# Graph network stack on one core: half of the edge keys through broadcast DMAs, and whole-head operations on the turned probabilities

### What does this kernel compute?

```python
def _build_mask(edge_index, edge_type, edge_type_weights, dtype):
    mask = jnp.full((N, N), -jnp.inf, dtype=dtype)
    mask = mask.at[src, dst].set(w[edge_type - 1])
    ...
q2 = (q @ wiq.T + biq).reshape(N, H, D).transpose(1, 0, 2)      # k2, v2 alike; H = 16, D = 64
scores = jnp.einsum('hnd,hmd->hnm', q2, k2) * scale + mask[None]
attn = jax.nn.softmax(scores, axis=-1)
out = jnp.einsum('hnm,hmd->hnd', attn, v2)
x = x + out @ wo.T + bo                                        # layer 1: attention
...
x = x + gcn(gcn(h))                                            # layer 2: sums over edges
x = x + sage(sage(h))                                          # layer 3: means over edges
W = jnp.zeros((OUTDIM, INDIM)).at[row, col].add(nnz_weight)    # layer 4: sparse weight, 384 columns hit
x = x + h @ W.T + bias
```

### What does the change do?

The kernel after does two things.

**Edge keys.** POOL writes the 6144 keys once to a list in HBM (`key_list`). Two DMAs read the keys of three steps each back, replicated to all 128 partitions (768 KB each), into `tmp`, which is free at that time. They are issued ahead of POOL's adds g = 3 and g = 6. The steps 0 to 5 work as before. For the steps 6 to 11 PE's `keys` is gone and `find_same` reads `tmp` in SBUF. Their sums lie in bank 6 or 7 by pairs of steps, and `fill_rows` takes two steps at a time, eight columns wide.

**Attention.** `probs_hi` and `probs_lo` handle the three blocks of a head in one operation of 3 x 384 columns each, where there were one of 768 and one of 384.

```diff
+    CHUNK = 3
+    U_PAIR = 2
+    U_FAN = U_DUPS // 2
...
+        def sums_of(u, units):
+            c = u % U_PAIR * 4 * GU if u >= U_FAN else 0
+            bank = 6 + (u // U_PAIR % 2 if u >= U_FAN else u % 2)
+            return ps[:, bank, c:c + 4 * GU * units]
...
+            eng.wait_ge(ids_flat, 1)
+            eng.dma_start(key_list[:].rearrange("(g p) -> g p", p=P), stage[:, 4 * P:5 * P]).then_inc(keys_out, 16)
+
+            def fan_keys(c):
+                k0 = (U_FAN + c * CHUNK) * BANK
+                eng.wait_ge(keys_out, 16)
+                eng.wait_ge(t_up, KT)
+                eng.dma_start(key_rows[c], key_list[k0:k0 + CHUNK * BANK].partition_broadcast(P)).then_inc(keys_in[c], 16)
 
             for g in range(G):
                 c, turn = g % CHAINS, g // CHAINS
-                eng.wait_ge(rows_up, g // GU + 1)
+                u = g // GU
+                eng.wait_ge(rows_up, u + 1 if u < U_FAN else U_FAN + (u - U_FAN) // U_PAIR + 1)
+                if g in (CHAINS, 2 * CHAINS):
+                    fan_keys(g // CHAINS - 1)
...
             def probs_hi(h):
-                for j, n in ((0, 2), (2, 1)):
+                for j, n in ((0, NT),):
                     eng.wait_ge(pt_up, h * NT + j + n)
                     k = h % 2 * NT + j
                     eng.activation(b_t[0][:, k:k + n, :], ps[:, 4 + j:4 + j + n, 0:N], ACT.Copy).then_inc(pt_hi, n)
...
             def find_same(u):
-                eng.wait_ge(keys_up, u + 1)
+                if u < U_FAN:
+                    eng.wait_ge(keys_up, u + 1)
+                    keys = ps[:, 6 + u % 2, :]
+                else:
+                    n = u - U_FAN
+                    eng.wait_ge(keys_in[n // CHUNK], 16)
+                    eng.wait_ge(shares_up, u - 1)
+                    keys = key_rows[n // CHUNK][:, n % CHUNK * BANK:(n % CHUNK + 1) * BANK]
...
             def probs_lo(h):
-                for j, n in ((0, 2), (2, 1)):
+                for j, n in ((0, NT),):
                     eng.wait_ge(pt_hi, h * NT + j + n)
...
-                        if 2 <= u < U_DUPS + 2:
-                            fill_rows(u - 2)
+                        if 2 <= u < U_FAN + 2:
+                            fill_rows(u - 2, 1)
+                        elif U_FAN + 2 < u < U_DUPS + 2 and u % U_PAIR:
+                            fill_rows(u - 3, U_PAIR)
...
             def shares_of(u):
+                if u >= U_FAN and u % U_PAIR == 0:
+                    eng.wait_ge(rows_up, max(U_FAN, U_FAN + (u - U_FAN) // U_PAIR - 1))
                 eng.wait_ge(keys_read, GU * (u + 1))
...
-                        if 1 <= u <= U_DUPS:
+                        if 1 <= u <= U_FAN:
                             keys(u - 1)
```

More of the change, by code:

```diff
@@ L93, in gnn_stack @@
         alike = sb("alike", [P, G])
-        last_of = sb("last_of", [P, GU])
-        moved = sb("moved", [P, GU])
+        last_of = sb("last_of", [P, U_PAIR * GU])
+        moved = sb("moved", [P, U_PAIR * GU])
         w_left = sb("w_left", [P, G])
@@ L128, in gnn_stack @@
         heads_out = [tmp[:, (2 * NT + j) * N:(2 * NT + j + 1) * N] for j in range(2)]
+        key_list = nc.dram_tensor("key_list", [E], F32, kind="Internal")
+        key_rows = [tmp[:, c * CHUNK * BANK:(c + 1) * CHUNK * BANK] for c in range(2)]
+        assert U_DUPS - U_FAN == CHUNK * len(key_rows) and U_FAN % U_PAIR == 0
+        def sums_of(u, units):
+            c = u % U_PAIR * 4 * GU if u >= U_FAN else 0
+            bank = 6 + (u // U_PAIR % 2 if u >= U_FAN else u % 2)
+            return ps[:, bank, c:c + 4 * GU * units]
         code = [wedge[:, 2, P + j * G:P + (j + 1) * G] for j in range(2)]
@@ L243, in gnn_stack @@
         keys_up = sem("keys_up")
+        keys_out = sem("keys_out")
+        keys_in = [sem(f"keys_in{c}") for c in range(2)]
         keys_read = sem("keys_read")
@@ L977, in find_same, with fill_rows @@
                     eng.wait_ge(small_read, 2)
-                eng.wait_ge(keys_up, u + 1)
+                if u < U_FAN:
[6 more added lines that the diff above has]
+                    keys = key_rows[n // CHUNK][:, n % CHUNK * BANK:(n % CHUNK + 1) * BANK]
                 for j in range(GU):
                     g = GU * u + j
-                    eng.scalar_tensor_tensor(same_key[:, u % 2, j, :], ps[:, 6 + u % 2, j * P:(j + 1) * P],
+                    eng.scalar_tensor_tensor(same_key[:, u % 2, j, :], keys[:, j * P:(j + 1) * P],
                                              idx[:, 4, g:g + 1], onward[:, :], ALU.is_equal, ALU.mult,
                                              accum_out=alike[:, g:g + 1]).then_inc(keys_read, 1)
[L985 to L989, removed]
+            def fill_rows(u, units):
+                g4 = slice(GU * u, GU * (u + units))
+                w = slice(0, GU * units)
+                eng.wait_ge(keys_read, GU * (u + units))
+                link(eng.tensor_scalar(last_of[:, w], alike[:, g4], 1.0, None, ALU.is_equal))
+                link(eng.scalar_tensor_tensor(moved[:, w], idx[:, 4, g4], outside[:, 0:1], last_of[:, w], ALU.subtract,
                                               ALU.mult))
-                eng.tensor_scalar(place[:, g4], moved[:, :], outside[:, 0:1], None, ALU.add)
-                eng.wait_ge(shares_up, u + 1)
-                sums = ps[:, 6 + u % 2, 0:4 * GU].rearrange("p (g a) -> p g a", a=4)
+                eng.tensor_scalar(place[:, g4], moved[:, w], outside[:, 0:1], None, ALU.add)
+                eng.wait_ge(shares_up, u + units)
+                sums = sums_of(u, units).rearrange("p (g a) -> p g a", a=4)
                 eng.tensor_copy(rows[:, g4, 1], sums[:, :, 0])
@@ L1386, in shares_of @@
                     eng.wait_ge(codes_up, 1)
+                if u >= U_FAN and u % U_PAIR == 0:
+                    eng.wait_ge(rows_up, max(U_FAN, U_FAN + (u - U_FAN) // U_PAIR - 1))
                 eng.wait_ge(keys_read, GU * (u + 1))
                 for j in range(GU):
-                    mm = eng.matmul(ps[:, 6 + u % 2, 4 * j:4 * j + 4], same_key[:, u % 2, j, :],
+                    mm = eng.matmul(sums_of(u, 1)[:, 4 * j:4 * j + 4], same_key[:, u % 2, j, :],
                                     shares[:, GU * u + j, :], start=True, stop=True)
```

### Where does the old version spend its time?

How to read it: one execution, slowest core, us unless ns; L and a number is a source line. 1 busy time by engine, 2 the same in 40 slices (tenths; PEclk the granted TensorE clock), 3 DMA queues, 4 the chain that set the end, 5 groups by cost and what they waited for, 6 DMA issues and landing times.

```text
span 604.5 us, 9478 instructions
## 1 busy us (share of the span) xinstructions
PE 583.7 (97%) x3486; PEld 540.2 (89%) x3486; DVE 407.0 (67%) x758; ACT 271.3 (45%) x452; POOL 220.6 (36%) x253
## 2 busy tenths in 40 slices
PE   3999999999999999999999999999989999999996
PEld 2899999999999997778999999888779999888785
DVE  6999996676688668998878643433795333525455
ACT  4433225333354449997245545322364333424211
POOL 5957888875859925666001000000010000000013
PEclk9999999999999999999999999999999999999999
DMA  9996657679985793002546454534163334553002
GB/s 228 318 332 130 124 113 132 124 171 238 250 173 154 118 158 54 2 2 36 122 115 113 111 158 134 172 106 137 36 104 101 110 111 132 165 177 113 1 23 82
DMA packets 109228, 78.24 MB, mean 129 GB/s; under 512 B 46713, under 2 KB 101860, under 8 KB 109184
## 3 DMA queue, kind: packets, MB, share of 16 engines
q1 hardware_dynamic: 95872, 62.21, 38.4%
q0 software_dynamic: 13104, 15.42, 14.7%
q10 hardware_dynamic: 208, 0.03, 0.0%
HBM read 70.68 MB, written 6.96 MB: 128 GB/s over the span
## 4 chain that ended last, share of the span: by engine, by line
PE 83%; DVE 8%; ACT 5%; issue 2%; DMA 1%; SPq 0%; DVEq 0%; ACTq 0%
PE ps L1335 24%; PE ps L1337 24%; PE ps L1336 24%; PE ps L1428 3%; ACT b_hi L735 2%; DVE b_lo L1039 2%; PE ps L1614 1%; PE ps L1629 1%; DMA x_sb<-in_x_dram 1%; DVE stats L910 1%; PE ps L1379 1%; PE ps L1684 1%; DVE x_sb L1215 1%; ACT tmp L728 1%; DVE b_lo L1206 1%
## 5 line engine op out<-in xcount | busy, mean ns | idle before, releaser
L1335 PE MATMUL ps<-a_hi,ring_hi 128*128 128x384 f32 (+1 forms) x320 | 107.4, 336 | 0.5 <-DVE a_lo L953 0.5
L1337 PE MATMUL ps<-a_lo,ring_hi 128*128 128x384 f32 (+1 forms) x320 | 107.0, 334 | 0.0
L1336 PE MATMUL ps<-a_hi,ring_lo 128*128 128x384 f32 (+1 forms) x320 | 106.9, 334 | 0.0
L904 DVE TENSOR_TENSOR ring_lo<-raw,ring_hi 128x1024 fp32r<-128x1024 f32 (+2 forms) x56 | 67.2, 1219 | 54.6 <-ACT ring_hi L597 54.4
L597 ACT ACTIVATE ring_hi<-raw 128x1024 fp32r<-128x1024 f32 (+2 forms) x56 | 57.5, 1046 | 57.7 <-PE ps L1337 57.7
L490 POOL DMA_INDIRECT cells<-rows,place x48 | 74.4, 1550 | 21.3 <-issue 11.3
L897 DVE STREAM_TRANSPOSE ps<-raw 128x1024 f32<-128x1024 f32 x56 | 69.9, 1250 | 0.3
L906 DVE TENSOR_TENSOR ring_lo<-ps,ring_hi 128x1024 fp32r<-128x1024 f32 x56 | 67.2, 1203 | 3.9 <-ACT ring_hi L602 3.9
L1336 PE MATMUL ps<-ring_hi,d_act 128*128 128x512 f32 (+2 forms) x172 | 66.1, 384 | 0.0
L1335 PE MATMUL ps<-b_hi,ring_hi 128*128 128x384 f32 x192 | 64.7, 337 | 0.0
L1337 PE MATMUL ps<-b_lo,ring_hi 128*128 128x384 f32 x192 | 64.2, 334 | 0.0
(11 more groups left out here) (263 smaller groups left out, 1317.0 us busy)
## 6 DMA issues: line engine op xcount, KB each, us to landing
raw<-in_L_gnn_W_dram SPq DMA_DIRECT2D x22, 512.0 KB, 3.6
raw<-in_L_gnn_W_self_dram SPq DMA_DIRECT2D x16, 512.0 KB, 4.1
raw<-in_L_gnn_W_neigh_dram SPq DMA_DIRECT2D x16, 512.0 KB, 3.9
cells<-d_act POOLq DMA_DIRECT2D x24, 192.0 KB, 6.7
raw<-in_L_gnn_wq_dram SPq DMA_DIRECT2D x32, 128.0 KB, 4.5
raw<-in_L_gnn_wiq_dram SPq DMA_DIRECT2D x32, 128.0 KB, 5.7
raw<-in_L_gnn_wk_dram SPq DMA_DIRECT2D x32, 128.0 KB, 2.6
raw<-in_L_gnn_wik_dram SPq DMA_DIRECT2D x32, 128.0 KB, 3.0
```

Of the source, the lines that this page charges most:

```text
L904: eng.tensor_tensor(d, r, as32(h), ALU.subtract).then_inc(w_lo, 1)
L1335: eng.matmul(out_, l[0], r[0], start=first, stop=False)
L1336: eng.matmul(out_, l[1], r[0], start=False, stop=False)
L1337: return eng.matmul(out_, l[0], r[1], start=False, stop=last)
```

### How fast was the old version?

| | |
|---|---|
| median of 3 runs | 606.18 us (605.72 to 606.89) |
| the profiled execution | 606.27 us, span 604.5 us |
| granted TensorE clock, mean | 0.999 |
| busy PE, DVE, ACT, POOL | 583.7, 407.0, 271.3, 220.6 us |
| edge steps on PE | about 25 to 82 us |
| attention, first turn to last `attend` | 230.5 to 287.5 us |

### Did it help?

Slower: a run takes 1.4% more time than it did.

The changed kernel takes **614.48 us** (median of 4, 613.61 to 615.81), the kernel before 606.41 beside it. The ratio is 1.0136, with a 95% interval of 1.0119 to 1.0153: 1.4% slower. The forecast was 614.0 in a range of 610 to 617.5. The profiled execution took 613.71 us, with a span of 611.9.

The account below looks back on a forecast made before the run. PE, busy 97% of the span, was taken as the bound, in the attention loop the chain through PE, VectorE and ScalarE. 606.27 - 2.3 (keys) + 5.7 (heads 0 to 12) + 4.4 (end) = 614.1, median 614.0, range 610 to 617.5 us.

Parts of the forecast that it names:

- keys off PE's path: First two projections, units 7 to 12: PE no longer turns keys, six times 0.38, 2.3 us gained.
- first broadcast lands: Edge keys: first replicated key DMA starts at 47, lands at 55 us, needed by 57.1, covered by 2 us.
- merged copy, subtraction: Attention: one operation of 1,152 columns takes 1.13 us on ScalarE and 1.36 us on VectorE.
- loop a head: Attention: turn 1.30, copy 1.24 and subtraction 1.42 run strictly one after another, 3.96 us a head.
- heads 0 to 12: Attention: twelve steps of 3.96 us take 47.5 instead of 41.8 us, 5.7 us more.
- end of attention: Heads 12 to 15 and last `attend`: third block's turn stands behind output projection slices, 4.4 us more.
- three hidden links: Attention: turn, copy and subtraction, pipelined by blocks, made a loop of 2.84 us, hidden under 3.48 a head.
- The point from which the loop decides: Attention: the loop of three engines costs time only once above 3.48 us, a head's time before.
- the rival of a loop of 3.7 us: Attention: merged forms shorter than linear, 2.6 + 3.2 us lost instead of 10.1, time 609.7; chance 0.06.
- the other work fits into 3.96 us: Attention loop: DVE and ACT need about 3.3 and 3.4 us a head, PE 3.4, so the loop sets the pace.
- What the merge saves in the loop: Attention: merged copy and subtraction are 0.07 and 0.06 us shorter than the pairs they replace.
- PE's waits: Attention: PE waits on the subtraction before nearly every turn, about 0.1 to 0.9 us each.

### Why was the prediction right, and which of its steps were off?

| step | forecast | measured |
|---|---|---|
| keys off PE's path | 0.38 x 6 = 2.3 us | units 4.375 for 4.75: 2.3 us; first key transposes to first turn 2.3; alone 2.4 to 2.7 by the ratios |
| `find_same` from SBUF | as from PSUM, ±0.1 an operation | 1.09 for 1.08 |
| fill of two steps | 0.73 | 0.77 |
| first broadcast lands | 55, needed by 57.1 | about 51, asked for at 55.0 |
| merged copy, subtraction | 1.13, 1.36 us | 1.134, 1.358 us |
| loop a head | 3.96 | 3.95 |
| heads 0 to 12 | +5.7 | 47.39 - 41.81 = +5.6 |
| end of attention | +4.4 | 19.58 - 15.13 = +4.45 |
| sum, profiled execution | 614.1 | 613.71, of which 0.5 less is the start |

The carrying argument, that three hidden links become a visible loop once each waits for a whole head, was tested by keeping the old widths with the new waits (4.00 us a head) and by each merge alone. It stands.

Five steps were off without moving the sum:
- The point from which the loop decides. The prediction put it at 3.48 us, the mean step. The steps alternate between 4.1 and 3.1, so a loop of more than 3.1 already costs in every second one. The kernel with the copy merged showed it: its loop of 3.55 us cost 3.6 us over heads 0 to 12 (45.39 for 41.81), where the prediction's rule gives 12 x 0.07 = 0.8. So the rival of a loop of 3.7 us would have cost more than the prediction's 2.6 us there.
- That the other work fits into 3.96 us, since VectorE, ScalarE and PE need 3.3 to 3.4 a head. Those are means too. The long step held 4.08 us of VectorE's work before, more than the loop of 3.96. The sum held because the same step has 3.84 of VectorE and 3.90 of PE after. Had it stayed at 4.08, the five long steps would have added 0.65 us (an estimate: 5 x 0.13). That it fits, by 0.05 us, is luck. Why VectorE has less to do in that step was not tried.
- What the merge saves in the loop: 0.13 us a head by the prediction's two savings, 0.05 by the kernel with whole-head waits. The sum took the merged links whole (1.24 and 1.42, measured 1.24 and 1.41) and did not rest on it.
- PE's waits. They were put at 0.1 to 0.9 us each. The first in the loop is 1.44, the others shown are just under 1.0, and the last heads have 1.7.
- The broadcast came about 4 us earlier than expected, since POOL reached it at 43.40 and not at 47. Its add g = 2 stands at 42.40 instead of 44.39. Of these 2.0 us, 0.9 are that POOL began the blanking transfers at 23.50 instead of 24.42. What moved it further was not tried. The landing itself, 7.9 us, was inside the range of 6.8 to 13.6.

The Trainium skill ("Perfetto Trace Analysis", section "Optimizing Scalar/DVE Operations") says that grouping into larger operations can improve throughput if the engine is saturated. The runs show 0.05 us a head gained by grouping, less than the estimate of 0.125 by its figure for DVE on PSUM, and about 10 us lost because the larger operations made PE wait. The same section of the Trainium skill says that where Scalar or Vector are not saturated, but cause bubbles on other engines, breaking instructions up may let work finish sooner. The trace agrees where that condition holds, at the end of attention: ACT and DVE are 71% and 84% busy there (7.99 and 9.48 of 11.29 us in the kernel before), and single blocks gain 0.43 to 0.55 us. In the loop, where they are 98% and 95% busy, single blocks cost 0.47. The window of the end, before:

```profile
276.18:287.47 11.29, 10.82 (x80) 9.92 (x78) 9.48 (x16) 7.99 (x17) 8.07 (x14) 1.00 0.30 48
```

### What carries over to other kernels?

Three engines that are each 95% busy or more may be passing the same tile round, and then the size of a hand-over matters more than the number of instructions. Before two operations are merged, add up the loop that the merged operation closes (all its parts, whole, one after another) and compare it with the shortest step that the loop has now, not with the mean. Where operations are to be merged for their fixed cost, look for a place where nobody waits for the first half; where a loop shows, as at the end of attention here, cut finer there alone.

### What did the runs show of the hardware?

- After a wait of 4.9 us, PE ran at half speed for 4.4 us. In the kernel with the late keys the windows view shows the granted clock (the third number from the right) at 0.78 in the wait, 0.63 in the unit behind it and 1.00 again in the next:

```profile
57.70:62.60 4.90, 0.08 (x1) 0.00 (x0) 1.26 (x9) 0.58 (x1) 3.99 (x5) 0.78 0.48 94
62.60:69.00 6.40, 6.33 (x28) 6.32 (x28) 6.08 (x13) 1.02 (x1) 5.01 (x4) 0.63 0.83 215
69.00:73.50 4.50, 4.50 (x30) 4.24 (x28) 3.37 (x15) 1.50 (x2) 3.89 (x3) 1.00 0.60 110
```

  Matmuls of 384 columns followed each other at 0.32 us until 67.1 (the level of 1.2 GHz) and at 0.17 then (2.4 GHz). That cost 2.1 us on top of the 4.9. Through the waits of 1.7 us and less in the kernel after, the windows of the loop and of the end of attention (275.16 to 294.74, where PE stands 5.7 us in all) both show a clock of 1.00. So in this kernel a single long wait was dearer than its length, and the short ones were not.
- The time to landing of the 24 KB list was 8.7 us, more than the 7.9 of a 768 KB broadcast (both shown with the edge keys). It was issued right behind 18 blanking transfers of 192 KB on the same queue. That these are the reason was not tried.
